# Token rows' transposes and gates two units later, expert choice and ranks one iteration later, two more shared tiles in the drain

**Trace summary.** One profiled execution on the slowest core, in us unless ns is written; L12 is line 12 of the kernel. 1 busy time (PEld: TensorE's weight loads), 2 busy tenths in 40 slices (PEclk: granted clock), 3 DMA queues, 4 the chain that ended last, 5 costly groups with the idle time before them and its releaser, 6 DMA issues.

```text
span 583.2 us, 14658 instructions
## 1 busy us (share of the span) xinstructions
PE 494.9 (85%) x4178; PEld 349.9 (60%) x4178; DVE 388.0 (67%) x1257; ACT 321.6 (55%) x727; POOL 270.8 (46%) x526
## 2 busy tenths in 40 slices
PE   3667999999889999999899877998899999999900
PEld 2222455555555555555555444987699999999900
DVE  5558776787788778777877745457565655556346
ACT  1213777667766676767676667353345444454533
POOL 4445303445644563455435545253025666666620
PEclk9987999999999999999999999898899999999965
DMA  8272331342222212221232100002302222222157
GB/s 260 61 223 54 99 89 42 88 119 68 57 58 77 72 46 62 73 71 42 72 82 59 35 12 15 20 10 84 85 22 81 67 75 81 70 77 68 45 173 259
DMA packets 63100, 45.94 MB, mean 79 GB/s; under 512 B 8787, under 2 KB 58555, under 8 KB 63052
## 3 DMA queue, kind: packets, MB, share of 16 engines
q1 hardware_dynamic: 58508, 36.92, 22.5%
q0 software_dynamic: 4544, 8.44, 4.4%
HBM read 25.19 MB, written 20.78 MB: 79 GB/s over the span
## 4 chain that ended last, share of the span: by engine, by line
PE 41%; issue 22%; POOL 16%; DVE 9%; DMA 5%; SPq 3%; POOLq 2%; ACT 1%; DVEq 0%; ACTq 0%
PE ps L1090 15%; PE ps L1079 4%; PE ps L1080 4%; PE ps L1081 4%; PE ps L714 3%; POOL xrows L434 3%; DVE negmax L942 3%; PE ps L689 3%; PE ps L702 2%; POOL t L401 2%; POOL y L404 2%; POOL t L403 2%; POOL t L402 2%; DMA ka<-dk 1%; DMA xs<-L_attn_x 1%
## 5 line engine op out<-in xcount | busy, mean ns | idle before, releaser
L942 DVE TENSOR_REDUCE negmax<-ps 128x2 f32<-128x512 f32 x256 | 171.4, 680 | 69.8 <-PE ps L689 67.3
L499 ACT ACTIVATE probs<-ps 128x512 f32<-128x512 f32 x256 | 138.6, 595 | 46.4 <-PE ps L702 46.0
L689 PE MATMUL ps<-ka,qa 128*128 128x512 bf16 x256 | 89.0, 396 | 17.4 <-DVE negmax L942 9.9
L702 PE MATMUL ps<-qa,ka 128*128 128x256 bf16 x512 | 79.3, 274 | 6.6 <-DMA qa<-mT 6.0
L434 POOL DMA_INDIRECT xrows<-xrow,slot x64 | 63.7, 996 | 20.5 <-issue 20.5
L714 PE MATMUL ps<-probs,vx 128*32 128x256 f32 x1024 | 69.5, 385 | 0.0
L1310 POOL DMA_INDIRECT orows<-vx,probs x40 | 42.1, 1053 | 51.3 <-DVE vx L1248 41.2
L702 PEld LDWEIGHTS ps<-qa,ka 128*128 128x128 bf16 x512 | 45.2, 100 | 31.1 <-ACT probs L499 12.2
L401 POOL TENSOR_TENSOR t<-y 128x2 f32<-128x2 f32 x48 | 9.7, 202 | 111.4 <-DVE y L827 105.7
L689 PEld LDWEIGHTS ps<-ka,qa 128*128 128x128 bf16 x256 | 24.1, 98 | 55.0 <-DVE negmax L942 40.2
L1310 POOL DMA_INDIRECT orows<-vx,ka x38 | 39.8, 1046 | 21.4 <-DVE vx L1248 13.3
(11 more groups left out here) (206 smaller groups left out, 1130.7 us busy)
## 6 DMA issues: line engine op xcount, KB each, us to landing
qa<-dq SPq DMA_DIRECT2D x32, 128.0 KB, 2.1
ka<-dk SPq DMA_DIRECT2D x128, 32.0 KB, 1.9
probs<-xrows SPq DMA_DIRECT2D x20, 129.0 KB, 2.2
ka<-xrows SPq DMA_DIRECT2D x19, 129.0 KB, 2.2
dq<-qk_parts SPq DMA_DIRECT2D x16, 128.0 KB, 2.3
dk<-qk_parts SPq DMA_DIRECT2D x16, 128.0 KB, 2.4
w1f<-L_ffn_W SPq DMA_DIRECT2D x1, 2048.0 KB, 9.0
records<-L_ffn_W SPq DMA_DIRECT2D x8, 256.0 KB, 3.3
```

The source lines that it names most:

```text
L499: nc.scalar.activation(probs[g % 2][:, 2 * (k % 2) + a, :, :].rearrange("p q t -> p (q t)"), ps_st[a], ACT.Exp).then_inc(s["exp_r"], 1)
L689: nc.tensor.matmul(ps_s1[q][:, :, :], qa[par][:, g, q * P:(q + 1) * P], ka[par][:, g, j:j + 2, :], start=True, stop=True).then_inc(s["s1_p ...
L702: last = nc.tensor.matmul(ps_st[a][:, q * S:(q + 1) * S], ka[bp][:, g, j, q * P:(q + 1) * P], qa[bp][:, g, :], start=True, stop=True)
L942: nc.vector.tensor_reduce(negmax[:, q, 2 * u:2 * u + 2], ps_s1[q], AX.X, ALU.max, negate=True).then_inc(s["max_r"], 1)
```

**Old kernel.**

- median of 3 runs: 582.91 us (581.46 to 590.32)
- the profiled execution: 585.09 us, its span 583.2 us
- TensorE matmul (PE) busy: 494.9 us, 85%
- VectorE (DVE) busy: 388.0 us, 67%
- ScalarE (ACT) busy: 321.6 us, 55%
- GpSimd (POOL) busy: 270.8 us, 46%

**Task.**

```python
x = x + attn(layernorm(x))                     # x: 16 x 256 x 128
    # q_c, k_c: q, k less their mean over d;  q_var, k_var: variances over d
    # attn = softmax(q_c @ k_c.T / d + q_var @ k_var.T / d) @ v, heads joined, @ Wo.T
x = x + moe(layernorm(x))
    # probs = softmax(x @ Wg); vals, idx = top_k(probs, 2); weights = vals / (sum(vals) + 1e-9)
    # y_e = silu(x @ W1[e] + b1[e]) @ W2[e] + b2[e]        F = 512
    # out = sum of the two weighted y_e + 0.1 * (silu(x @ Ws1 + bs1) @ Ws2 + bs2)
```

**Patch.** The transposes of the token rows (X2T) go from unit 4 to unit 6 on TensorE and with their copy on ScalarE, the gates (RT) from unit 5 to unit 7. The expert choice (route) moves on VectorE from units 5 and 6 of one iteration to units 0 and 1 of the next, the ranks on TensorE (POS) from unit 7 to unit 2 of the next iteration, and VectorE's work on them (places) from units 0 to 2 to units 3 and 4. Two steps change banks (OTT0 from 1 to 2, POS from 2 to 1), and the count gets a name of its own in bank 2. The list of shared tiles that run in the drain grows from 11 to 13 of 16.

```diff
-        MISC = dict(OTT1=0, MT=1, VAR=2, OTT2=0, V=0, OTT3=2, T=0, X2T=1, QK=0, RT=1, ONT=2, WO=0, OTT0=1, POS=2)
+        MISC = dict(OTT1=0, MT=1, VAR=2, OTT2=0, V=0, OTT3=2, T=0, X2T=1, QK=0, RT=1, ONT=2, WO=0, OTT0=2, POS=1, CNT=2)
...
-        shared_at = [(B + 1, u) for u in range(2, UNITS)] + [(B + 2, u) for u in (0, 1, 2, 4, 5)]
+        shared_at = [(B + 1, u) for u in range(2, UNITS)] + [(B + 2, u) for u in (0, 1, 2, 4, 5, 6)] + [(B + 3, 0)]
...
-                        if u == 4 and has(i, 3):
+                        if u == 6 and has(i, 3):
                             b = i - 3
                             act.wait_ge(s["x2t_ps"], b + 1)
...
-                    if u == 4 and has(i, 3):
+                    if u == 6 and has(i, 3):
                         b = i - 3
                         pe.wait_ge(s["xrow_r"], b + 1)
                         bank = misc("X2T", "x2nT_r", b + 1)
...
-                    if u == 5 and has(i, 3):
+                    if u == 7 and has(i, 3):
                         b = i - 3
                         pe.wait_ge(s["x2nT_r"], b + 1)
                         bank = misc("RT", "lg_r", b + 1)
...
-                    if u == 7 and has(i, 3):
-
-                        b = i - 3
+                    if u == 2 and has(i, 4):
+
+                        b = i - 4
                         pe.wait_ge(s["taken_r"], b + 1)
                         pe.wait_ge(s["tsum_r"], b + 1)
                         bank = misc("POS", "pos_r", b + 1)
...
-                        prev[:] = ("x2_r", i - 2), ("on_r", (i - 2) * G + 1), ("pos_r", i - 3)
+                        prev[:] = ("x2_r", i - 2), ("lg_r", i - 3), ("on_r", (i - 2) * G + 1)
...
-                nc.tensor.matmul(misc("POS", "", 0)[:, 0:NE], ones_b[:, :], taken_sum[:, :], start=True, stop=True).then_inc(s["cnt_ps"], 1)
+                nc.tensor.matmul(misc("CNT", "", 0)[:, 0:NE], ones_b[:, :], taken_sum[:, :], start=True, stop=True).then_inc(s["cnt_ps"], 1)
...
                     if has(i, 4):
-                        put(places(i - 4, par), (0, 0), (0, 1), (1, 0), (1, 1), (2, 0))
+                        put(route(i - 4), (0, 0), (0, 1), (1, 0), (1, 0), (1, 1), (1, 1))
+                        put(places(i - 4, par), (3, 0), (3, 1), (4, 0), (4, 1), (4, 1))
                     if has(i, 3):
                         _, _, *rest = statistics(i - 3, 1 - par, taken_before=2)
                         put(rest, (0, 0), (0, 1), (1, 0), (4, 1))
-                        put(route(i - 3), (5, 0), (5, 1), (6, 0), (6, 0), (6, 1), (6, 1))
...
-            c(nc.vector.tensor_copy(cnt[:, :], v["mi"]["POS"][:, 0:NE]))
+            c(nc.vector.tensor_copy(cnt[:, :], v["mi"]["CNT"][:, 0:NE]))
```

**Predicted.** TensorE was taken to set the time in the attention iterations; gain and loss per iteration came out about even, and 1 us gained in the drain made 582.9 - 1 = 582 us, with a range of 574 to 591 us.

**Outcome.** The kernel needs nearly the same time, 0.5% more.

The changed kernel takes 585.99 us (median of 9 runs, 584.4 to 588.46), the kernel before 583.52 us (median of 9): a ratio of 1.005 with a 95% interval of 1.003 to 1.0069. The ratios in this document are those of the means of the fast runs, and here one slow run of the kernel before, 590.32 us, is left out. The changed kernel is slower, by 2.5 us between the medians, and within 2%. The time lies in the forecast range, but 582 us, 1 us less than before, was forecast.

What follows compares the result with a forecast made beforehand.

Steps and rivals of the forecast that it cites:

- The new wait: Maxima's transposes at the iteration's start wait in bank 1 for VectorE's read of the gates; TensorE idles about 0.8 us.
- How much later the transposes come, and what is given back: Maxima's transposes come about 0.4 us later, part given back at the copied maxima's transfer; gain and loss about even.
- some 0.4 us earlier at this place: At the turn of the iteration VectorE was to reach its read behind the first maximum some 0.4 us earlier.
- The transfer's wait: TensorE's wait for the copied maxima's transfer, 0.3 us an iteration, was to give back part of the transposes' delay.
- busy till then anyway: ScalarE was said to be busy until the maxima's transfer, so later transposes would partly be given back there.
- The gain of the moves: Per attention iteration, the token rows' wait gone and a shorter wait for the maxima, together about 0.5 us.
- the transposes' wait for the token rows: TensorE's wait ahead of the token rows' transposes, 0.37 us an iteration, was to go by placing them two units later.
- taking the expert choice off VectorE's units 5 to 7: Relief of VectorE's crowded units, to shorten the wait for the maxima from 0.5 us to an estimated 0.35 us.
- The wait for the maxima: TensorE's wait at the turn of the iteration, 0.5 us, was to shrink to an estimated 0.35 us.
- The drain: Token rows' waits go, but two added tiles delay the count and list; an estimated 1 us gained.
- The forecast 4 us of idle time: In the drain TensorE idles some 4 us, as fewer tiles are left to cover the list and first fetch.
- The waits for the token rows there: TensorE's waits for the token rows in the drain, the largest 2.02 us, were to go.

**Why the prediction was wrong: the bank's wait was paid in full.**

The main cause: the transposes of the row maxima, with which each iteration of the attention begins, now share their PSUM bank with the gates, whose read by VectorE stands behind the first maximum of the next iteration. This costs 0.94 us in every iteration, more than the 0.67 us that all the moves gain (an iteration takes 19.67 us before, 19.93 us after, and 19.00 us after with the gates in another bank). With only the gates put into bank 2 and the heads' first output transposes (OTT0) back into bank 1, the changed kernel takes 576.61 us in place of 585.99 us, 1.1% less than the kernel before on its chip; with only the corresponding exchange of banks put into the kernel before, that takes 593.27 us in place of 582.79 us.

Point by point:

- **The new wait.** The prediction named this wait and put TensorE's idle time at about 0.8 us an iteration; the matmuls show 9.7 us in 12 waits, 0.81 us. This was right, and so was its cause: with the bank unchanged and the read moved ahead of that first maximum, the wait fell to 0.7 us in all and the time to 576.98 us.
- **How much later the transposes come, and what is given back.** This is the step that failed. The prediction took VectorE as some 0.4 us earlier at this place, so that the transposes would come only about 0.4 us later, and had part of that given back where TensorE waited for the transfer of the transposed maxima (0.3 us an iteration before), so that loss and gain were even. VectorE was not earlier: counted from the weight load of the iteration's last score product, its read behind the first maximum ends 1.87 us later, before 1.88 us (means of seven iterations). The transposes start 1.98 us behind that load in place of 0.99 us, a whole microsecond later; with the gates in bank 2 it is 0.99 us again. And next to nothing of it came back: the bank costs 0.94 us of period. The transfer's wait is gone in the changed kernel, but it is nearly gone (0.8 us in 220 us) with the gates in bank 2 too, so its end belongs to what the moves gain; the prediction had set it against the bank's wait. ScalarE, which copies the transposed maxima, was not "busy till then anyway": after the change its copy waits for the late transposes, 10 times in the stretch from 100 to 320 us and 6.6 us in all, where before no such wait shows in it:

```profile
ACT mT L504 <- PE ps L672: 6.6, 10, 0.9
```

- **The gain of the moves.** The prediction summed 0.37 us for the transposes' wait for the token rows and 0.15 us for taking the expert choice off VectorE's units 5 to 7. The sum, 0.5 us, was near the measured 0.67 us, but its parts were not, and that it was near is partly luck. Taking away only the wait for the token rows, by a shorter chain of the small GpSimd operations that lead to these rows, which leaves work out, brought 0.72 us an iteration (571.44 us in place of 582.82 us); with all work left in, by an earlier start of that chain, it brought 0.46 us (576.43 us in place of 583.36 us), because another step on VectorE then came later. Moving only the choice and the ranks made the kernel slower (593.95 us, 0.40 us an iteration), mostly because the choice then delays the start of that chain; with the chain started earlier in both, the move still cost 0.12 us. The wait for the maxima, which was to shrink to 0.35 us, is 0.60 us (6.6 us in 11 iterations). No run shows a gain from VectorE's relief.
- **Why 0.37 us was too small a price.** The matmuls' row shows 0.37 us of idle time at the token rows; the weight loads of the same transposes sat idle for 0.66 us. Where the wait is gone, with either of the two edits of GpSimd's chain, the weight loads of the score products on the two sides of these transposes stand 2.73 us apart in place of 3.35 us, 0.62 us less. For the bank's wait the matmuls show 0.81 us and the period moved by 0.94 us. The Trainium skill's page Perfetto Trace Analysis, section Identifying the Most-Contended Engine, calls the busy share of matmuls no good measure of how near TensorE is to its limit and names in its place the share of peak FLOPs and the busy share of the weight loads. It speaks of busy time; here the same held for idle time, 0.66 us on the weight loads against a measured 0.62 us.
- **The drain.** 1 us of gain was forecast; from the last maxima's transposes to the end it is 244.7 us before and 245.0 us after, and so no gain. The forecast 4 us of idle time ahead of the first fetched tile came (5.2 us). The waits for the token rows there, 3.5 us in all, went as forecast, but nothing was won by it: with 11 shared tiles in the drain in place of 13 the changed kernel takes 587.0 us, with waits of 1.9 and 1.8 us at the gates and the ranks of the last sequence. The two tiles seem to fill gaps that the later transposes open; added to the kernel before, they cost 2.4 us. Where the rows' wait is taken away with the transposes left where they were (the shorter chain on GpSimd), the same stretch takes 239.6 us. What sets the drain's length in the changed kernel is not shown.

The sum of what was measured: 0.26 us of period (19.93 less 19.67) in the middle of the loop, and less or the reverse at its ends, so that it is 1.6 us from the first maxima's transposes to the last; and 0.3 us behind them. That makes 1.9 us in the profiled executions; the medians differ by 2.5 us.

**What to carry to other kernels.**

When a step moves, look up who uses its PSUM bank next and where the reader of its result stands in its own engine's order: a read that moves across one long instruction can make the next user of the bank wait for that instruction. Exchange the banks of two steps before giving such a move up; here it turned 0.5% slower into 1.1% faster. Put a wait of the bounding engine to the price of its whole stall, the weight loads' idle time beside the matmuls'. Credit nothing at a later wait unless that wait is still there once the rest of the change has acted and count on no engine's being earlier because it has less to do: here VectorE, freed of the choice in units 5 to 7, read its result as far behind the last score product as before. Before two rows of waits are compared, compare the number of records behind them.

**What the runs showed that was not expected.**

- A single maximum on VectorE (0.67 us) ahead of a copy of 0.16 us decides some 9 us of the kernel: with the copy behind it 585.99 us, ahead of it 576.98 us.
- One edit of VectorE's order (the first guess of an inverse root, from which GpSimd's chain to the token rows starts, half a unit sooner) in the kernel before brings 1.2% (576.43 us), as much as the whole change with its banks exchanged.
- The eight writes of 129 KB that pad the experts' regions in DRAM take 8.5 us to issue on one queue, and the first fetch of a routed tile waits 2.9 us for their landing. Split over two queues they hardly hold up the fetch (0.5 us), but the scatter of the last token rows, issued beside them, then does (6.6 us), and the fetch starts no earlier.
